# The front of a transformer tail, moved in chunks of eight images into the stages on either side of it

**Profile.** The page is one execution under the profiler, slowest core; times in us unless marked ns, Lnnn a source line. Parts: engine busy times, 40 slices in busy tenths (PEclk is TensorE's granted clock), DMA queues, the critical chain, the costliest instruction groups (busy, mean ns, idle before and its releaser), DMA issues. The chain is left out here.

```text
span 1265.6 us, 47895 instructions
## 1 busy us (share of the span) xinstructions
PE 1142.5 (90%) x22476; PEld 664.0 (52%) x22476; DVE 516.2 (41%) x465; ACT 472.0 (37%) x875; POOL 67.6 (5%) x122
## 2 busy tenths in 40 slices
PE   3799999799999999999999998999999981699974
PEld 2456666555555555655555555444444441647722
DVE  2655765344445443444453433111001102567843
ACT  1145555223333334133333342333333340256524
POOL 2000000000000000000000000110111111000000
PEclk8899999899999999999999999999999995889986
DMA  9254447286666767777677774556665504400001
GB/s 316 88 191 143 143 143 218 94 298 215 212 217 211 215 212 209 236 211 208 208 208 208 208 210 127 122 137 140 141 142 137 131 19 109 90 1 2 2 1 17
DMA packets 54772, 194.23 MB, mean 153 GB/s; under 512 B 19408, under 2 KB 19664, under 8 KB 45008
## 3 DMA queue, kind: packets, MB, share of 16 engines
q1 hardware_dynamic: 45616, 138.74, 41.2%
q0 software_dynamic: 8960, 52.44, 10.6%
HBM read 138.18 MB, written 52.95 MB: 151 GB/s over the span
## 5 line engine op out<-in xcount | busy, mean ns | idle before, releaser
L597 ACT ACTIVATE x_now<-psum,conv_bias 128x512 f32<-128x512 f32 x256 | 176.6, 690 | 467.8 <-PE psum L439 449.4
L439 PE MATMUL psum<-dft,vt 128*32 128x128 f32 x8192 | 243.1, 273 | 5.6 <-issue 5.5
L439 PEld LDWEIGHTS psum<-dft,vt 128*32 128x32 f32 x8192 | 221.3, 110 | 45.1 <-issue 45.1
L687 DVE STREAM_TRANSPOSE vt<-psum 128x1024 f32<-128x1024 f32 x64 | 126.9, 1983 | 235.0 <-PE psum L372 235.0
L664 DVE STREAM_TRANSPOSE ft<-psum 128x1024 f32<-128x1024 f32 x50 | 101.2, 2024 | 281.2 <-PE psum L309 281.2
L399 PE MATMUL psum<-halo,conv 128*128 128x512 f32 x384 | 180.3, 611 | 0.7 <-issue 0.7
L413 PE MATMUL psum<-halo,conv 64*32 64x512 f32 x3072 | 176.7, 592 | 0.0
L580 ACT ACTIVATE spec<-psum 32x128 f32<-32x128 f32 x384 | 146.7, 382 | 40.4 <-PE psum L323 36.4
L657 DVE STREAM_TRANSPOSE xt<-x_now 128x1024 f32<-128x1024 f32 x100 | 124.0, 1242 | 63.4 <-ACT x_now L597 57.3
L413 PEld LDWEIGHTS psum<-halo,conv 64*32 64x32 f32 x3072 | 53.4, 106 | 114.6 <-issue 114.4
L399 PEld LDWEIGHTS psum<-halo,conv 128*128 128x128 f32 x384 | 69.7, 191 | 77.9 <-issue 71.3
(11 more groups left out here) (148 smaller groups left out, 752.3 us busy)
## 6 DMA issues: line engine op xcount, KB each, us to landing
halo<-activations SPq DMA_DIRECT2D x512, 132.0 KB, 5.1
activations<-x_now POOLq DMA_DIRECT2D x48, 1056.0 KB, 7.2
halo<-activations SPq DMA_DIRECT2D x64, 528.0 KB, 4.1
wspec<-in_spec SPq DMA_DIRECT2D x16, 1024.0 KB, 10.2
xcol<-in_xcol SPq DMA_DIRECT2D x16, 384.0 KB, 4.4
x_now<-in_ser SPq DMA_DIRECT2D x2, 1056.0 KB, 7.0
t_lq<-in_onehot SPq DMA_DIRECT2D x1, 2048.0 KB, 16.7
t_kr<-in_causal SPq DMA_DIRECT2D x1, 2048.0 KB, 27.6
```

Source lines behind the costliest of these rows:

```text
L439: z = mm(acc[u][g:g + 32, 128 * ih:128 * ih + 128], vt[:, k, 4 * u + ih, r, :], ix[:, s, :], start=False, stop=True, skip_group_check=True)
L597: copy(x_now[:, k, 16 * u:16 * u + 16, 0:G], acc[u].rearrange("p (i j) -> p i j", j=G), ACT.Prelu, bias=conv_bias[:, l:l + 1], alpha=SLOPE ...
L687: vec.transpose(vt[:, k].rearrange("p h r o -> p (h r) o").rearrange("p y o -> p o y"), backed.rearrange("p a b -> p (a b)").rearrange("p ...
```

**Timings so far.**

| what | value |
|---|---|
| median of 3 runs | 1266.18 us (1263.61 to 1267.09) |
| the profiled execution: time, span | 1267.84 us, 1265.6 us |
| TensorE busy (matmul) | 1142.5 us, 90% of the span |
| VectorE, ScalarE, GpSimd busy | 516.2, 472.0, 67.6 us |
| TensorE clock granted, mean | 0.955 of full |
| TensorE idle before the mode products of `mix`, 60 to 1060 us | 4.3 us |
| TensorE idle before the column inverse of `columns_back`, 60 to 1060 us | 5.2 us |

**Computes.**

```python
h = tower(x)                      # 32 images of 64x64: four spectral + 3x3 convolution layers, a pointwise head
h = h + attn(layernorm(h), W)     # row attention inside each image
h = h + ffn(layernorm(h), ...)    # experts' attention, gate, two small dense layers
...
def attn(nodes, W):               # 64 tokens of 64 features an image
    x = einsum('bnf,fg->bng', nodes, W)
    p = softmax(einsum('bnf,bmf->bnm', x, nodes) / 8)
    return einsum('bnm,bmf->bnf', p, nodes)

def ffn(x, ...):
    sx = einsum('bsh,ndh->bnsd', x, hl_w) + hl_b          # "H"
    q = einsum('bnsd,neod->bneso', sx, wq)                # "Q0", "Q1"
    k = einsum('bnsd,nod->bnso', sx, wk)                  # "K"
    v = einsum('bnsd,nod->bnso', sx, wv)                  # "V"
    att = softmax(einsum('bnesd,bntd->bnest', q, k) * 4 + causal)
    ...                                                   # values, gate, layernorm, fc1, fc2, layernorm, gate
```

**Patch.** Both blocks become one, in which the tail's buffers lie over buffers of the tower that are free by then. The front of the tail is cut into four chunks of eight images (four tower pairs), and each chunk into steps: L0 and L1 (first norm), T1 (transpose), U, S, E, M (row attention), M1 and M2 (second norm), T2 (transpose), H, Q0, Q1, K, V. `SLOTS` gives steps of chunks 0, 1 and 2 to three places within a pair of the last layer, `STEPS` gives the rest of chunk 2 and all of chunk 3 to turns of the score loop; one step, T2 of chunk 2, stands between tower and loop. A step's matmuls go to a bank of PSUM that is idle at that place, and TensorE waits before the bank's next use until the step is drained. The constants and masks are loaded early, and GpSimd loads a chunk's tokens after each fourth pair's store. The loop's transposed probabilities use one bank where there were two. At the ends of the layers, the last spectra are copied by ScalarE and VectorE together, `mix` waits for them in two parts, and `convolve_rows(T, 1)` stands behind `mix` where it stood before it.

```diff
-    build_tower(...)
-    build_tail(...)
...
+        SLOTS = {(5, 2): ("L0", "L1"), (6, 1): ("T1",), (6, 2): ("U",), (7, 0): ("S",), (7, 1): ("E",),
+                 (7, 2): ("M", "M1", "M2"), (8, 1): ("T2",), (8, 2): ("H",), (9, 0): ("Q0",), (9, 1): ("Q1",),
+                 (9, 2): ("K",), (10, 0): ("V",)}
+        STEPS = {1: (2, "H"), 2: (2, "Q0"), 3: (2, "Q1"), 4: (2, "K"), 5: (2, "V"), 7: (3, "L0"), 8: (3, "L1"),
+                 9: (3, "T1"), 10: (3, "U"), 11: (3, "S"), 13: (3, "E"), 14: (3, "M"), 15: (3, "M1"), 16: (3, "M2"),
+                 17: (3, "T2"), 18: (3, "H"), 19: (3, "Q0"), 20: (3, "Q1"), 21: (3, "K"), 22: (3, "V")}
+        ORDER = ("T1", "U", "S", "E", "M", "T2", "H", "Q0", "Q1", "K", "V")
+        def slot(p, which):
+            return [(q, step) for q in range(3) for step in SLOTS.get((p - 4 * q, which), ())]
...
             for p in range(PAIRS):                       # GpSimd
                 store_h(p)
+                if p % 4 == 3:
+                    load_tokens(p // 4)
...
+            def front(q, step, to):                      # TensorE
+                if step in ORDER:
+                    n = ORDER.index(step)
+                    if n > 0:
+                        drained(pe, q, ORDER[n - 1])
+                    elif q > 0:
+                        drained(pe, q - 1, "V")
+                if step in ("T1", "T2"):
+                    pe.wait_ge(s_table, 16)
+                    pe.wait_ge(t_norm, 2 * q + 1 + (step == "T2"))
+                    for m in range(4):
+                        a = nc.tensor.transpose(bank(to)[0:64, 128 * m:128 * m + 128], zn[:, m, :], ident)
+                    a.then_inc(t_turn, 1)
+                elif step == "U":
+                    mm(bank(to)[0:64, :], cst["w_attn"][0:64, 0:64], zT[:].rearrange("p m n -> p (m n)"),
+                       start=True, stop=True).then_inc(t_u, 1)
...
             def last_pair(p):
...
                     for u in range(4):
                         convolve_centre(T, u)
+                    fronts(p, 0)
+                    fronts_read(p - 1, 2)
                     head_hidden(p - 1, 0)
                     convolve_rows(T, 0)
                     convolve_rows(T, 1)
+                    fronts(p, 1)
                     head_hidden(p - 1, 2)
...
                 if p < LAST:
+                    fronts_read(p, 0, 1)
                     columns_back(T + 1)
...
+                fronts(p, 2)
...
             def boundary(l):
...
                 columns_forward(T + 1)
+                mix(l)
                 convolve_rows(T, 1)
-                pe.wait_ge(s_spec, T + 2)
-                mix(l)
                 columns_back(T)
...
             def turn_prob(j):
...
-                if j >= 2:
-                    pe.wait_ge(s_pc, j - 1)
+                if j >= 1:
+                    pe.wait_ge(s_pc, j)
...
+            pe.wait_ge(s_h, PAIRS)
+            front(2, "T2", 3)
             for i in range(B + 3):
...
+                if i in STEPS:
+                    front(*STEPS[i], 3)
...
+            def front(q, step, of):                      # VectorE
+                if step == "L0":
+                    dve.wait_ge(t_load, 8 * 16 * (q + 1))
...
+                elif step in ("L1", "M2"):
+                    dve.wait_ge(t_std, 2 * q + 1 + (step == "M2"))
+                    link(vec.reciprocal(inv, root))
+                    vec.tensor_tensor(zn[:], cen[:], wide(inv, W), ALU.mult).then_inc(t_norm, 1)
```

More of the change, by code:

```diff
@@ L30 @@
 XCOL = 48
+TAIL = [("ident", 128), ("w_attn", 128), ("hl", 256), ("hl_b", 1), ("wq", 256), ("wk", 64), ("wv", 64),
+        ("kmask", 4), ("vmask", 4), ("pick", 46), ("gate", 64), ("gate_b", 16), ("rep", 256), ("back", 1024), ("foldc", 64),
+        ("ones16", 128), ("cen", 128), ("fc1", 128), ("fc1_b", 1), ("fc2", 128), ("fc2_b", 1), ("ln_g", 1),
+        ("ln_b", 1), ("fnorm_g", 1), ("fnorm_b", 1), ("eps", 1), ("last", 68)]
 def dft_constants():
@@ L171, in build_tower @@
         s_hst = [sem("s_hst0"), sem("s_hst1")]
+        consts = sb("consts", [128, sum(n for _, n in TAIL)])
+        at, cst = 0, {}
+        for name, n in TAIL:
+            cst[name] = consts[:, at:at + n]
+            at += n
+        ident = cst["ident"]
+        h_in = sb("h_in", [128, 4, 2, G])
+        h0 = sb("h0", [128, 4, W])
+        h1 = sb("h1", [128, 16, W])
+        zn = sb("zn", [128, 4, W])
+        cen = sb("cen", [128, 4, W])
+        sq = sb("sq", [128, 4, W])
+        little = sb("little", [128, 8, 4])
@@ new lines, in build @@
+        late = spare_h[:, 2048:8192].rearrange("p (a k n) -> p a k n", a=6, k=2)
+        alive = spare_h[:, 2048:4096].rearrange("p (b s) -> p b s", b=B)
+        fx, live, hx, hm, ht, fo = (late[:, n] for n in range(6))
+        bank = lambda a, n=1: psum[:, a:a + n, :].rearrange("p a b -> p (a b)")
+        t_load = sem("t_load")
+        t_mask = sem("t_mask")
+        t_zero2 = sem("t_zero")
+        t_h0 = sem("t_taken")
+        t_dve = sem("t_dve")
+        t_var = sem("t_var")
+        t_std = sem("t_std")
@@ new lines, in build @@
+        t_norm = sem("t_norm")
+        t_turn = sem("t_turn")
+        t_turned = sem("t_turned")
+        t_u = sem("t_u")
+        t_uc = sem("t_uc")
+        t_s1 = sem("t_s1")
+        t_dif = sem("t_dif")
+        t_exp = sem("t_exp")
+        t_tr = sem("t_tr")
+        t_trc = sem("t_trc")
+        t_msg = sem("t_msg")
+        t_md = sem("t_md")
+        t_hl = sem("t_hl")
+        t_sx = sem("t_sx")
+        t_qp = sem("t_qp")
+        t_qd = sem("t_qd")
+        t_kp = sem("t_kp")
+        t_kd = sem("t_kd")
@@ new lines, in build @@
+        t_vp = sem("t_vp")
+        t_vd = sem("t_vd")
+        s_table = sem("t_table")
+        s_sc = sem("t_sc")
+        s_df = sem("t_df")
+        s_pr = sem("t_pr")
+        s_pt = sem("t_pt")
+        s_pc = sem("t_pc")
+        s_av = sem("t_av")
+        s_oc = sem("t_oc")
+        s_q = sem("t_q")
+        s_num = sem("t_num")
+        s_rec = sem("t_rec_ready")
+        s_dv = sem("t_dv")
+        s_res = sem("t_res")
+        s_gl = sem("t_gl")
+        s_gd = sem("t_gd")
+        s_ge = sem("t_ge")
@@ new lines, in build @@
+        s_gs = sem("t_gs")
+        s_rep = sem("t_rep")
+        s_ml = sem("t_ml")
+        s_cen = sem("t_cen")
+        s_sqr = sem("t_sqr")
+        s_vr = sem("t_vr")
+        s_ln = sem("t_ln")
+        s_sd = sem("t_sd")
+        s_nm = sem("t_nm")
+        s_fxn = sem("t_fx_ready")
+        s_f1 = sem("t_f1")
+        s_rl = sem("t_rl")
+        s_hm = sem("t_hm_ready")
+        s_f2 = sem("t_f2")
+        s_ht = sem("t_ht_ready")
+        s_fin = sem("t_fin")
+        s_fe = sem("t_fe")
@@ new lines, in build, with den, divisor @@
+        s_fee = sem("t_fee")
+        s_out = sem("t_out")
+        s_stored = sem("t_stored")
+        def den(g):
+            return psum[:, 6 + g % 2, 0:128]
+        def divisor(m):
+            return psum[:, 6 + m // 4 % 2, 256:512] if m < 12 else psum[:, m - 12, 0:256]
+        gates = bank(6)
+        centred = [bank(7), bank(1)]
+        varied = [bank(2), bank(3)]
+        first = [bank(4), bank(5)]
+        second = [bank(6), bank(0)]
+        final = [[bank(6), bank(7)], [bank(0), bank(1)]]
@@ L254, in _ @@
                         load_halo(T)
+                    if l == NL - 1 and p == 3:
+                        sp.wait_ge(s_mix, 4 * NL)
+                        sp.dma_start(lq[64:128].rearrange("p b e s -> p (b e s)"), onehot_d).then_inc(t_mask, 16)
+                        sp.dma_start(kr[64:128].rearrange("p b n t -> p (b n t)"), causal_d).then_inc(t_mask, 16)
                 if l < NL - 1:
                     load_halo((l + 1) * PAIRS)
+            for k in range(2):
+                sp.wait_ge(s_out, k + 1)
+                for b2 in range(2):
+                    sp.dma_start(out_d[16 * k + b2:16 * k + 16:2].rearrange("b y x -> y b x"),
+                                 h1[64 * b2:64 * b2 + 64, 8 * k:8 * k + 8, :]).then_inc(s_stored, 16)
+            sp.wait_ge(s_stored, 64)
         @block.gpsimd
@@ L464, in first_pair, with fronts, fronts_read @@
+            def fronts(p, which):
+                for q, step in slot(p, which):
+                    pe.wait_ge(s_vt, (NL - 1) * PAIRS + p + 1)
+                    front(q, step, 5 if which == 2 else 7)
+            def fronts_read(p, *which):
+                for w in which:
+                    for q, step in slot(p, w):
+                        if step in ORDER:
+                            drained(pe, q, step)
             def first_pair(p):
@@ L557, in _, with scores @@
             head_out(LAST)
+            def scores(i):
+                if i == 0:
+                    pe.wait_ge(t_mask, 32)
+                if i % 8 == 0:
+                    pe.wait_ge(t_qd, 2 * (i // 8) + 2)
+                    pe.wait_ge(t_kd, i // 8 + 1)
+                if i >= 2:
+                    pe.wait_ge(s_df, i - 1)
+                for eh in range(2):
```

(227 more changed lines are left out.)

712 lines of the change are left out of this document (189 added, 523 removed).

**After the run.** New time over old: 0.9707, so faster.

The kernel takes 1228.14 us (median of 4 runs, 1226.04 to 1232.76) where the one before takes 1266.31 us (1263.61 to 1267.09). The ratio is 0.9707, with a 95% interval of 0.9676 to 0.9738.

What follows compares the result with a forecast made beforehand. Bound first by TensorE (last layer), then by a chain in which nothing overlaps. Sum: 1266 - 85 + 22 + 14 + 8 + 2 - 3 = 1224 us, between 1206 and 1242 us 8 times in 10.

Steps and rivals of the forecast that it cites:

- Takes about 85 us off the path: Between last head output (1046.5) and score loop (1132.0): nearly all of about 85 us leaves the path, sum term -85.
- Two and a half chunks cost the last layer 22 us: Last layer, TensorE busy 80 of 80 us: chunks cost their full 22 us, VectorE and ScalarE draining without new waits.
- The estimate of 9 us a chunk: TensorE time of one chunk: five projections at 0.95 us, plus transposes, scores, messages and values at a quarter of old time.
- The way to the slower side: Some 33 chunk steps each stall in-order TensorE 1.6 us more through late drains: 1277 us; chance of slower 0.03.
- The masks cost nothing: Mask loads: the forecast's sum has no term for them.
- The loop grows by 22 us, of that 14 TensorE time and 8 stops: Score loop: one and a half chunks add 14 us; fourth chunk's VectorE chains and root table switches stop it about 8.
- The reordered layer ends win 3 us: Layer ends: reordering wins about 3 us of the idle time at the mix and behind it.
- The one step left between tower and loop, a transpose, costs 2 us: Before the loop: the remaining step costs 2 us.
- what follows the loop stayed: Behind the loop: everything stays as it is, with no term in the sum.

**Why the prediction was right.**

The prediction was 1224 us, between 1206 and 1242; the kernel takes 1228.14 us. The main cause is that the stretch between the tower's last output and the loop, 85.77 us before, is 0.90 us after, and that the same work costs 25.4 us within the last layer and 17.9 us within the loop. Term by term:

- **Takes about 85 us off the path: right.** The two traces show 84.87 us less. Of the old stretch, 20.4 us lay before the tail's first computing operation (1046.26 to 1066.64: the end of the tower's block, the first load, its landing) and 65.4 us in the front itself. From this trace, merging the blocks alone could win about the first part; that is an estimate, and no run has the blocks merged with the front uncut. With the same steps in the merged kernel but in a row, 149.9 us stood between output and scores, and the kernel took 1338.81 us. So it is the overlap that carries the gain: steps that take 37.5 us a chunk in a row (TensorE busy for 18.3 of them, at the lower clock, granted at 0.50) cost 10 to 12 us a chunk between other work (25.4 us for two and a half chunks, 17.9 us for one and a half). That is about their TensorE time at the full clock: 10.4 us for the first chunk, added up from its matmuls in the last layer.
- **Two and a half chunks cost the last layer 22 us: measured 25.4 us.** The estimate of 9 us a chunk was 1 us low. TensorE stays busy for 80 of 80 us, and the drains on VectorE and ScalarE added no wait in the middle of the layer, as was forecast. At its end they did: the root of the third chunk's second norm stands before the head on ScalarE, which waits 2.2 us there for VectorE's sums of that norm, and TensorE waits 2.7 us for the head where it had waited 1.4. It is the wait for VectorE and not the root itself: with the roots made copies TensorE's wait stayed 2.7 us. The way to the slower side, 1.6 us of stall at each of 33 steps, did not come, though the code has 44 such steps of TensorE (11 a chunk): the steps brought these 1.3 us of idle time and, in the loop, 3.3 us.
- **The masks cost nothing: missed, and the largest error.** The sum had no term for them. Moved from the idle stretch into the last layer, the loop's two masks, loads of 2 MB each and both at once, cost 8.1 us: the kernel with no step in the layer still took 267.21 us there, against 259.07 before, and with the loads in sixteen pieces the changed kernel's layer fell from 292.65 to 284.5 us. The two figures come from different kernels and agree. TensorE stopped for 3.5 and 2.2 us within rows of matmuls that wait on no semaphore, and later waited 1.2 us for a halo; behind the first stop eight matmuls took 5.00 us that take 3.71 in the pair before. The 8.1 us are more than all that the measured time has over the forecast (4.1 us). In pieces the kernel took 1224.55 us, but the intervals overlap (0.9635 to 0.9697 against 0.9676 to 0.9738).
- **The loop grows by 22 us, of that 14 TensorE time and 8 stops: measured 19.5 us.** The steps' TensorE time is 14.6 us of it and the idle time that comes with them 3.3 us; 1.7 us are there without any step, and the single bank for the transposed probabilities, which the sum left out, costs no more than these. The stops were sized more than twice too large, and their cause was half wrong: with the roots made copies, and five table loads of 1.28 us gone from the loop, it fell by only 1.2 us and the whole kernel took 1231.01 us, no less. TensorE's waits for ScalarE's copies of the probabilities were 2.6 us in the whole loop and fell to 1.2 us, so most of a table load did not reach TensorE; that ScalarE makes up for it while TensorE works at other turns is argued and not tested. The Trainium skill (ScalarE: Activation LUTs, "What ACT_TABLE_LOAD costs") puts a switch at 1283 ns and a drain of 1380 ns more; the trace has the 1283 ns, and no such drain beside it (the copy before a load ends at 1100.68, the load runs from 1100.70 to 1101.98, the root starts at 1102.00).
- **The reordered layer ends win 3 us: right.** The last layer's first full pair starts 3.06 us earlier; the wait for the transposed modes, 4.0 us over three layers, is gone, as a convolution now stands between the mode products and their use, and the wait for the last spectra fell by 1.3 us. This part was not run alone.
- **The one step left between tower and loop, a transpose, costs 2 us: measured 0.9 us,** and what follows the loop stayed within 0.22 us, as forecast.

The errors made up for each other in part: layer +3.4, masks +8.1, loop -2.5, the step between -1.1 give 7.9 us over the sum. The profiled span of 1231.0 us is 7.0 over it; the median of the runs is 4.1 over it.

**What to carry to other kernels.**

A chain of short steps that hand work from engine to engine can cost little more than its time on the busiest engine when it is dealt out in small pieces among other work, and several times that in a row: here 10 to 12 us a chunk against 37.5 us, part of which is the clock at half. When loads are moved from an idle stretch into a full one, price them there too, and try them in pieces beside the loads that the stage needs: here that took back 8.1 us of the stage, though the gain of the whole kernel is within the spread of its runs. Before pricing a stall on an engine that isn't the limit, look how long the limiting engine waits for that engine at all: 6.4 us of table loads in the loop were worth 1.2 us of it.

**What the runs showed of the hardware that had not been expected.**

With the DMA engines at 0.97 of their time (800 to 840 us), TensorE stopped for 3.51 us in a row of matmuls without any semaphore to wait for. In four kernels the stop came behind the same 39th matmul of that row. Beside the two large mask loads it lasted 3.51 us, 3.53 us in the kernel with its roots made copies and 3.24 us in the one with its chunks in a row; with the same loads in pieces it lasted 0.22 us. Here is the one with the chunks in a row (timeline):

```profile
815.61 1.27 PE L636 MATMUL psum<-dft,vt 128*32 128x128 f32 x39
820.12 2.26 PE L636 MATMUL psum<-dft,vt 128*32 128x128 f32 x48 [3.24 <-issue]
```

The profile's waits name only "issue" there, but the traces hold more. They have a DMA queue of its own for instructions (176 packets and 2.88 MB over the span, so 16 KB a packet). Counted through TensorE's instructions in order of time (weight loads, matmuls and semaphores), all the 81 stops of over 0.2 us that the five traces put down to "issue" from 60 to 1060 us stand at the same place of every 256 instructions, within three, and TensorE goes on 1.2 to 1.7 us after a packet of that queue has ended. At the stop of 3.51 us the packet ended at 817.94 and TensorE went on at 819.61; with the masks in pieces the packet ended at 814.63 and TensorE went on at 816.02. So what TensorE waited for was the next piece of its own program, and that piece came later beside the large loads. That it queued behind them on the DMA engines is the likely reason; this much is argued and not shown.

The Trainium skill (Runtime: NRT & Kernel Launch, "Instruction fetch mechanics") says that engines fetch their program by DMA while they run and that crossing into the next piece is mostly hidden. The 0.22 us agrees with that; beside two loads of 2 MB it was not hidden. Nor is it so only there: the kernel before, which loads no mask in its layers, stops for 3.57 us at 228.84 us, with the DMA engines at 0.91 from 222 to 229 us.
